# A block of two low-rank-adapter sums around an RWKV layer: fp32r passes for v, a reordered first step, and a last batch handled by tiles

## The chip, the cores and the metric

The kernel runs on one core of a Trainium2 chip. The metric is device time in microseconds (us) of one execution. The engines are PE (TensorE, with its weight loads shown apart as PEld), DVE (VectorE), ACT (ScalarE), POOL (GpSimd) and SP (SyncE, which issues most DMAs). Each engine works through its own list of instructions in order; semaphores order them among each other.

## The reference, cut to what matters

`x` is 8 x 512 x 256 (batches, tokens, channels), fp32.

```python
# W, bias: 8 of 32 adapters, chosen by ids and weighted
def adapters(x):            # one 256 x 256 product, in effect
    return einsum('k,kod,bsd->bso', weights, W[ids], x) + einsum('k,ko->o', weights, b[ids])

x = x + 0.5 * adapters(layernorm0(x))                    # x1
y = layernorm0(x)
# --- RWKV layer on y
h = layernorm(y, ln1_g, ln1_b); hh = time_shift(h)
k = (h*tm_k + hh*(1-tm_k)) @ Wk.T
v = (h*tm_v + hh*(1-tm_v)) @ Wv.T
r = (h*tm_r + hh*(1-tm_r)) @ Wr.T
y = y + (sigmoid(r) * wkv(time_decay, time_first, k, v)) @ Wo.T     # xa
h = layernorm(y, ln2_g, ln2_b); hh = time_shift(h)
kk = square(relu((h*cm_k + hh*(1-cm_k)) @ Wck.T))        # 1024 hidden
y = y + sigmoid((h*cm_r + hh*(1-cm_r)) @ Wcr.T) * (kk @ Wcv.T)
x = x + y                                                # x2
x = x + 0.5 * adapters(layernorm0(x))                    # x3, the output
```

`wkv` is a recurrence over the 512 tokens with a running maximum; per channel it is a ratio of two exponentially decayed sums.

## The kernel before, in words

**Tiles.** A batch has 512 tokens: 4 tiles of 128 tokens. A batch in token layout is a tile [128, 4, 256]; in channel layout it is [128, 2, 512] (2 halves of 128 channels). PSUM is used as four pairs of banks (`pair`, L137); each bank holds 512 fp32 columns. `PAIR` and `PAIR_BUT` (L197, L198) say which pair each product uses, and `take` (L281) makes PE wait until the bank's former content was read.

**Precision.** Two ways of multiplying are used. The products with plain fp32 tiles (k, v and r through `front`, L355; the output product; the channel values) go as fp32. The keys (L384), the gate (L400) and the second adapter product (L310) go as three fp32r passes: both operands are split into a high part (an ACT copy to fp32r) and a rest (a DVE subtraction, `..._lo`), and high by high, high by low and low by high are added up in PSUM.

**Steps.** After a prologue that loads weights, sums up the adapters and takes batch 0 through the first half (time mixing), a loop runs over e = 0 to 7 with f = e + 1. Step e does the second half (channel mixing and the second adapter sum) of batch e, and beside it the first half of batch f. There is no planner: the order on each engine is the order of calls at the ends of the blocks: PE L451 to L500, ACT L686 to L759, DVE L1025 to L1102, POOL L1187 to L1230.

PE in step e: transposes of x1(f) (`turn_x1`), keys 0 to 3, transposes of x2(e-1) (`turn_x2`), k and v of f, keys 4 and 5, r of f, keys 6 and 7, second adapter product of e-1, the gate (L411), half of the values of tile 0 (L423), the output product of f (L306), the other values of tiles 0 and 1, the transposes of the normalized xa(f) (`turn_xa`, L297 `ident,normed`), the values of tiles 2 and 3.

DVE in step e: `value_sum` and statistics of e-1, `mixes(f)` (L848, gives xk and xv), `gate_input_rest(e)` (L977, xcr_lo), `second_rest(e-1)` (L952, x2t_lo), `wkv_exponents(f)` (L864), `wkv_states(f)` (L872) and on to `wkv_gated` (L907, whose product rwkv L917 feeds the output product), `add_second(e-1)` (L1011), `add_first(f+1)` (L809), `add_output(f)` (L919, waits for the output product), statistics, `norm_output(f)` (L930, feeds `turn_xa`), `value_sum(e, 0)` (L987), `norm_first(f+1)`, `mix_ck` (L942), `key_input_rest` (L966), `mix_cr`.

ACT in step e: `h1_of(f)`, `key_relu` and `key_square` of the keys (L614, L622), `gate_input_high` (L597), `x2t_of(e-1)` (L642, the high part of the transposed x2), `scaled_difference(f)` (L661), the exponentials (L668, L681), a table load, logarithm and reciprocal (L633), another table load, the tanh of r (`time_gate`, L656), the last relus and squares, the tanh of the gate (L631), `residual_of(f)` (L604), `stats_x(f+2)` (L530), `h2_of(f)` and its mixes.

POOL in step e: bias for x2 of the second bank (`bias_to_x2(e-1, 1)`, L1181), `mix_r(f)` (L1165), `hold_exponents(f)` (L1167: L1172 for each half and L1171 for the last), after aa is done `bias_to_x(f+1, 0)`, after rwkv is done `bias_to_x(f+1, 1)` (both L1139), `attention_sum(f)` (L1179), small powers (L1119), and `bias_to_x2(e, 0)` at the step's end.

The last batch (LAST = 7) has its second adapter product in two halves of two tiles, L495 to L500.

## Time and profile before

| | |
|---|---|
| median of 3 runs | 445.81 us (445.05 to 447.63) |
| profiled execution, device time | 445.64 us |
| its span, first to last instruction | 443.9 us |
| PE busy | 426.9 us (96%), granted clock 0.996 of full speed |
| DVE busy | 379.4 us (85%) |
| ACT busy | 296.0 us (67%) |
| POOL busy | 180.0 us (41%) |
| DMA moved | 18.51 MB, mostly in the first 33 us |

The span is the time between the first and the last instruction that the profiler saw; the device time of the same execution is 1.7 us more. Busy time is not peak use: matmuls overlap each other, so the time between the starts of two matmuls says what one costs, not its duration. In a timeline each row is one instruction, or several alike back to back (xN), with its start and duration in us, its line, what it writes and reads, and in brackets the idle time of the engine before it and what ended it. One middle step lasts some 47.7 us.

### The profile page before, as it was taken

Reading aid. Unit: us, or ns where it says so; the run is one execution under the profiler, and the core shown is the slowest. Engines: PE = TensorE matmul, PEld = TensorE weight load, DVE = VectorE, ACT = ScalarE, POOL = GpSimd, SP = SyncE. Lnnn points to the kernel's source line nnn. Section 1 sums busy time; section 2 is a strip of 40 time slices with the busy share of each in tenths; the row PEclk is TensorE's granted clock in tenths of the full one; section 3 lists DMA queues with packets and bytes.
Section 4 is the critical chain, followed back from the end, with each engine's and each line's share of the span. In section 5 each row is a group of like instructions: output and inputs, shape, how many; then the busy total and the mean of one; then the engine's idle time right before and its main releaser. Section 6 shows DMA issues by size and latency. Waiting matters only on the chain. (4 is left out here: it accounts for less than half of the span.)

```text
span 443.9 us, 6124 instructions
## 1 busy us (share of the span) xinstructions
PE 426.9 (96%) x2014; PEld 332.6 (75%) x2014; DVE 379.4 (85%) x769; ACT 296.0 (67%) x541; POOL 180.0 (41%) x161
## 2 busy tenths in 40 slices
PE   8989996989999999999999999999999999999995
PEld 8865873568857885698759885888579865988984
DVE  3989989799999899989999999989998999776134
ACT  1158767695789568984888578956894489736400
POOL 1545053626561465427352746156533444042010
PEclk9999998999999999999999999999999999999999
DMA  6990001001000200011001100010001000100101
GB/s 206 390 396 29 1 0 47 1 1 49 1 0 1 83 13 0 0 50 47 1 0 47 49 1 1 0 48 1 0 1 49 2 0 0 49 0 1 48 1 48
DMA packets 15954, 18.51 MB, mean 42 GB/s; under 512 B 1066, under 2 KB 13618, under 8 KB 15922
## 3 DMA queue, kind: packets, MB, share of 16 engines
q1 hardware_dynamic: 14522, 17.05, 10.8%
q10 hardware_dynamic: 1400, 1.07, 0.8%
q8 instruction: 16, 0.26, 0.2%
q14 instruction: 16, 0.13, 0.1%
HBM read 13.92 MB, written 4.19 MB: 41 GB/s over the span
## 5 line engine op out<-in xcount | busy, mean ns | idle before, releaser
L423 PE MATMUL pair<-wcv_sb,kk 128*128 128x256 f32 x512 | 114.3, 379 | 0.0
L423 PEld LDWEIGHTS pair<-wcv_sb,kk 128*128 128x128 f32 x512 | 96.1, 190 | 12.4
L393 PE MATMUL pair<-xck_hi,wck_hi 128*128 128x512 f32 x128 | 58.0, 453 | 0.7 <-ACT kk L620 0.7
L394 PE MATMUL pair<-xck_hi,wck_lo 128*128 128x512 f32 x128 | 50.6, 395 | 0.0
L397 PE MATMUL pair<-xck_lo,wck_hi 128*128 128x512 f32 x128 | 50.6, 395 | 0.0
L1139 POOL TENSOR_TENSOR x2b<-xs,bias_bc 128x512 f32<-128x512 f32 x15 | 25.6, 1706 | 58.1 <-DVE xs L993 58.1
L1139 POOL TENSOR_TENSOR x<-x,bias_bc 128x512 f32<-128x512 f32 x14 | 18.1, 1298 | 63.4 <-DVE rwkv L917 36.3
L620 ACT ACTIVATE kk<-pair 128x512 f32<-128x512 f32 x64 | 36.4, 594 | 8.1 <-PE pair L397 8.1
L564 ACT ACTIVATE h<-pair,vec 128x512 f32<-128x512 f32 x16 | 11.6, 774 | 42.7 <-PE pair L297 42.7
L624 ACT ACTIVATE kk<-kk 128x512 f32<-128x512 f32 x64 | 37.8, 639 | 0.5
L1119 POOL TENSOR_TENSOR rstd_x<-vare_x,nhalf 128x4 f32<-128x4 f32 (+1 forms) x25 | 30.3, 1213 | 17.5 <-DVE vare_x L777 16.2
L1179 POOL TENSOR_TENSOR xs<-x,xa 128x512 f32<-128x512 f32 x16 | 20.5, 1283 | 39.8 <-DVE xa L923 39.6
L1165 POOL TENSOR_TENSOR xr<-xr,h 128x512 f32<-128x512 f32 x16 | 19.4, 1231 | 35.4 <-ACT xr L666 35.4
L393 PEld LDWEIGHTS pair<-xck_hi,wck_hi 128*128 128x128 f32 x128 | 24.1, 188 | 12.0 <-ACT kk L620 4.1
L325 PE MATMUL pair<-xk,wk_sb 128*128 128x512 f32 x64 | 30.6, 623 | 2.4 <-DVE xk L862 2.4
L394 PEld LDWEIGHTS pair<-xck_hi,wck_lo 128*128 128x128 f32 x128 | 24.1, 188 | 7.7 <-issue 3.3
L306 PE MATMUL pair<-wo_sb,rwkv 128*128 128x256 f32 x128 | 29.0, 380 | 0.4 <-issue 0.4
L325 PE MATMUL pair<-xv,wv_sb 128*128 128x512 f32 x64 | 28.8, 592 | 0.0
L325 PE MATMUL pair<-xr,wr_sb 128*128 128x512 f32 x64 | 28.8, 592 | 0.0
L397 PEld LDWEIGHTS pair<-xck_lo,wck_hi 128*128 128x128 f32 x128 | 24.0, 187 | 6.3 <-DVE xck_lo L971 0.4
L306 PEld LDWEIGHTS pair<-wo_sb,rwkv 128*128 128x128 f32 x128 | 24.2, 190 | 4.0 <-issue 0.7
L875 DVE TENSOR_TENSOR_SCAN work<-work 128x512 f32<-128x512 f32 x16 | 19.6, 1226 | 8.0 <-ACT work L679 8.0
(144 smaller groups left out, 1008.6 us busy)
## 6 DMA issues: line engine op xcount, KB each, us to landing
x<-in_x_dram SPq DMA_DIRECT2D x8, 512.0 KB, 3.5
out_dram<-xs SPq DMA_DIRECT2D x16, 256.0 KB, 2.1
xt<-in_xt_dram SPq DMA_DIRECT2D x4, 512.0 KB, 7.8
work<-in_ffn_w_dram ACTq DMA_DIRECT2D x4, 256.0 KB, 4.5
work<-in_ffn_w_dram SPq DMA_DIRECT2D x4, 256.0 KB, 5.0
kk<-in_wck_dram SPq DMA_DIRECT2D x1, 1024.0 KB, 9.8
xs<-in_xt_dram SPq DMA_DIRECT2D x2, 512.0 KB, 10.9
wcv_sb<-in_wcv_dram SPq DMA_DIRECT2D x1, 1024.0 KB, 12.6
```

What stands on the lines that cost most here:

```text
L306: last = nc.tensor.matmul(bank_of(stage, b, i)[:, t * C:(t + 1) * C], src[:, h, tok:tok + P], w[:, h, :], start=h == 0, stop=h == CH - 1)
L325: last = nc.tensor.matmul(bank, w[:, h, o * P:(o + 1) * P], src[:, h, :], start=h == 0, stop=h == CH - 1)
L393: nc.tensor.matmul(key_bank(n), wck_hi[:, h, cols], xck_hi[:, h, :], start=h == 0, stop=False)
L394: nc.tensor.matmul(key_bank(n), wck_lo[:, h, cols], xck_hi[:, h, :], start=False, stop=False)
L397: last = nc.tensor.matmul(key_bank(n), wck_hi[:, h, cols], xck_lo[:, h, :], start=False, stop=h == CH - 1)
L423: last = nc.tensor.matmul(bank_of("kv", e, i)[:, t % TB * C:(t % TB + 1) * C], kk[:, n, tok:tok + P], wcv_sb[:, n, :], start=n == 0, stop= ...
L620: nc.scalar.activation(kk[:, n, :], key_bank(n), ACT.Relu).then_inc(relu_done, 1)
L624: nc.scalar.activation(kk[:, n, :], kk[:, n, :], ACT.Square).then_inc(sq_done, 1)
L875: nc.vector.tensor_tensor_scan(bb[:, h, 1:PAD], eb_s[:, h, 0:T], eb_v[:, h, 0:T], 0.0, ALU.mult, ALU.add).then_inc(bb_done, 1)
L1119: nc.gpsimd.tensor_tensor(dst, src, power, ALU.pow).then_inc(done, 1)
L1139: nc.gpsimd.tensor_tensor(dst, tile, bias_bc[:, :].rearrange("p (a c) -> p a c", a=1).broadcast_to([P, tiles, C]), ALU.add).then_inc(done, 1)
L1179: nc.gpsimd.tensor_tensor(tok_bank(xs[f % 2], i), tok_bank(x1[f % X1], i), tok_bank(xa, i), ALU.add).then_inc(xs_done, 1)
```

## The change

Five things are changed.

1. **v as fp32r.** For f of 1 and more, `front_v` issues per output half 6 fp32r matmuls in place of 2 fp32 ones. The weight is split once (`setup_wv` on ACT, `value_weight_rest` on DVE after `add_output(0)`; the rest lies in the place of wv_sb). The input is split in each step: `value_input_high` on ACT (in the place of `thr`) and `value_input_rest` on DVE (in the place of xv itself). xcr_lo lies in the place of xcr.
2. **Order in the steps.** DVE: `second_rest(e-1)`, `value_input_rest(f)`, `wkv_exponents(f)`, and only then `gate_input_rest(e)`, before `wkv_states(f)`. ACT: the relus 0 to 3 follow each other without squares between them; square 0 comes after `scaled_difference`, squares 1 to 3 after relu 7, squares 4 to 7 behind the gate's tanh and the residual. POOL: `bias_to_x2(e-1, 0)` moves from the end of step e-1 to the place after aa is done, and both `bias_to_x(f+1, .)` come after rwkv is done.
3. **First step.** DVE: x statistics of batch 2 go to ACT (`ON_ACT` 2), `second_weight_rest` and `gate_weight_rest` move behind the mixes. POOL: `attention_sum(0, .)` no longer waits for xck_lo and comes before the powers. ACT: `gate_input_high(0)` comes after relu 3.
4. **The last batch's end.** `LAST_PARTS` cuts the four tiles in parts of 2, 1 and 1. Each part has its own sum, transposes, split, product, addition and store. PE runs part 0's transposes and product between the values of tiles 2 and 3.
5. **Semaphores and banks** that go with it: `x2b_parts` for `x2b_done`, y2 and kv banks of the last batch.

```diff
@@ tensor
             def front_v(f):
-                front("v", f, xv, wv_sb, xv_done, t1_done, vp_ps)
+                if f == 0:
+                    front("v", f, xv, wv_sb, xv_done, t1_done, vp_ps)
+                    return
+                if f == 1:
+                    pe.wait_ge(s_wv_lo, 1)
+                for o in range(CH):
+                    take(pair_of("v", f), o, t1_done, 2 * f + o + 1)
+                    for h in range(CH):
+                        cols = slice(o * P, (o + 1) * P)
+                        if o == 0:
+                            pe.wait_ge(xv_hi_done, 2 * (f - 1) + h + 1)
+                        nc.tensor.matmul(bank_of("v", f, o), wv_hi[:, h, cols], xv_hi[:, h, :], start=h == 0, stop=False)
+                        nc.tensor.matmul(bank_of("v", f, o), wv_lo[:, h, cols], xv_hi[:, h, :], start=False, stop=False)
+                        if o == 0:
+                            pe.wait_ge(xv_lo_done, 2 * (f - 1) + h + 1)
+                        last = nc.tensor.matmul(bank_of("v", f, o), wv_hi[:, h, cols], xv_lo[:, h, :], start=False, stop=h == CH - 1)
+                    last.then_inc(vp_ps, 1)
...
+            last_values(0, 0, range(HB))
+            last_values(0, 1, range(HB))
+            last_values(1, 2, range(HB // 2))
+            last_turn(0)
+            last_values(1, 2, range(HB // 2, HB))
+            last_values(2, 3, range(HB // 2))
+            last_second(0)
+            last_turn(1)
+            last_values(2, 3, range(HB // 2, HB))
+            last_second(1)
+            last_turn(2)
+            last_second(2)
@@ scalar
+            def setup_wv():
+                act.wait_ge(s_wload["wv"], 16)
+                nc.scalar.activation(wv_hi[:, :, :], wv_sb[:, :, :], ACT.Copy).then_inc(s_wv_hi, 1)
+            def value_input_high(f):
+                for h in range(CH):
+                    act.wait_ge(xv_done, 2 * f + h + 1)
+                    if h == 0:
+                        act.wait_ge(gated_done, 2 * (f - 1) + 2)
+                    nc.scalar.activation(xv_hi[:, h, :], xv[:, h, :], ACT.Copy).then_inc(xv_hi_done, 1)
...
             def time_gate(f):
+                act.wait_ge(vp_ps, 2 * f + 2)
...
             keep_first(5)
+            setup_wv()
+            stats_x(2)
             keep_first(6)
...
                 key_relu(e, 0)
-                gate_input_high(e)
-                key_square(e, 0)
+                if e > 0:
+                    gate_input_high(e)
                 key_relu(e, 1)
-                key_square(e, 1)
                 if e == 0:
                     h1_of(f)
                 key_relu(e, 2)
-                key_square(e, 2)
                 key_relu(e, 3)
                 if e == 0:
+                    gate_input_high(e)
                     keep_first(7)
                 if has(e - 1):
                     x2t_of(e - 1)
                 if has(f):
+                    value_input_high(f)
                     scaled_difference(f)
-                key_square(e, 3)
+                key_square(e, 0)
...
+                for n in range(1, HB // 2):
+                    key_square(e, n)
+                channel_gate(e)
+                if has(f):
+                    residual_of(f)
                 for n in range(HB // 2, HB):
                     key_square(e, n)
-                channel_gate(e)
-                if has(f):
-                    residual_of(f)
@@ vector
+            def value_weight_rest():
+                dve.wait_ge(s_wv_hi, 1)
+                dve.wait_ge(vp_ps, CH)
+                nc.vector.tensor_tensor(wv_lo[:, :, :], wv_sb[:, :, :], wv_hi[:, :, :].bitcast(F32), ALU.subtract).then_inc(s_wv_lo, 1)
+            def value_input_rest(f):
+                for h in range(CH):
+                    dve.wait_ge(xv_hi_done, 2 * (f - 1) + h + 1)
+                    nc.vector.tensor_tensor(xv_lo[:, h, :], xv[:, h, :], xv_hi[:, h, :].bitcast(F32), ALU.subtract).then_inc(xv_lo_done, 1)
...
             add_output(0)
+            value_weight_rest()
             norm_output(0)
...
-            second_weight_rest()
-            stats_x(2)
-            gate_weight_rest()
...
                     mixes(f)
+                if has(e - 1) and has(f):
+                    second_rest(e - 1)
+                if has(f):
+                    value_input_rest(f)
+                if e == 0:
+                    second_weight_rest()
+                if has(f):
+                    wkv_exponents(f)
+                if e == 0:
+                    gate_weight_rest()
                 gate_input_rest(e)
                 if has(f):
-                    if has(e - 1):
-                        second_rest(e - 1)
-                    wkv_exponents(f)
                     wkv_states(f)
...
+            last_sum(0)
+            last_stats(0)
+            last_rest(0)
+            last_sum(1)
+            last_stats(1)
+            last_add(0)
+            last_rest(1)
+            last_sum(2)
+            last_stats(2)
+            last_rest(2)
+            last_add(1)
+            last_bias(2)
+            last_add(2)
@@ gpsimd
             hold_exponents(0)
+            attention_sum(0, 0)
+            attention_sum(0, 1)
             inverse_std("xa", 0)
             first_inverses(1)
-            pool.wait_ge(xck_lo_done, CH)
-            attention_sum(0, 0)
-            attention_sum(0, 1)
...
                     hold_exponents(f)
+                if has(e - 1):
+                    if has(f):
+                        pool.wait_ge(aa_done, 2 * f + 2)
+                    bias_to_x2(e - 1, 0)
                 if has(f + 1):
-                    pool.wait_ge(aa_done, 2 * f + 2)
+                    pool.wait_ge(rwkv_done, 2 * f + 2)
                     bias_to_x(f + 1, 0)
-                    pool.wait_ge(rwkv_done, 2 * f + 2)
                     bias_to_x(f + 1, 1)
...
-                bias_to_x2(e, 0)
```

The functions of the end (`last_values`, `last_turn`, `last_second`, `last_high`, `last_rest`, `last_sum`, `last_stats`, `last_bias`, `last_add`) do for part j what `channel_values`, `turn_x2_part`, `second_product_part`, `x2t_part`, `second_rest_part`, `value_sum`, `value_stats`, `bias_of_last` and `add_second` do for a bank of two tiles.

## Rows read from the trace of the kernel before

**Rows 1.** Busy time by stretch: stretch, then us busy (count) per engine, granted clock.
```profile
60.00:80.00 20.00, 15.82 (x60) 10.26 (x59) 18.00 (x39) 14.89 (x25) 10.35 (x9) 0.91 0.08 26
...
180.00:230.00 50.00, 49.85 (x233) 38.23 (x232) 47.05 (x93) 38.49 (x75) 23.76 (x20) 1.00 0.07 22
```

**Rows 2.** Timeline of PE: start, duration (us), engine, line, operation, count [idle before].
```profile
122.86 1.04 PE L297 MATMUL pair<-ident,xs 128*128 128x128 f32 x8
...
218.33 1.04 PE L297 MATMUL pair<-ident,xs 128*128 128x128 f32 x8
...
222.64 3.60 PE L325 MATMUL pair<-xv,wv_sb 128*128 128x512 f32 x8
...
226.30 0.39 PE L394 MATMUL pair<-xck_hi,wck_lo 128*128 128x512 f32 x1
...
226.53 0.39 PE L397 MATMUL pair<-xck_lo,wck_hi 128*128 128x512 f32 x1
...
237.97 0.28 PE L411 MATMUL pair<-wcr_hi,xcr_hi 128*128 128x256 f32 x1
...
251.17 1.38 PE L297 MATMUL pair<-ident,normed 128*128 128x128 f32 x8
```

**Rows 3.** Timeline of VectorE (DVE) over one middle step.
```profile
205.94 1.37 DVE L844 TENSOR_SCALAR normed<-x,mv_x,rboth 128x256 f32<-128x256 f32 x4
...
208.67 2.25 DVE L971 TENSOR_TENSOR xck_lo<-xk,xck_hi 128x512 fp32r<-128x512 f32 x2
...
218.74 1.29 DVE L982 TENSOR_TENSOR xcr_lo<-xcr,xcr_hi 128x512 fp32r<-128x512 f32 x2
...
221.15 1.22 DVE L867 TENSOR_TENSOR_SCAN work<-decay,pair 128x512 f32<-128x512 f32 x1
...
227.75 1.23 DVE L875 TENSOR_TENSOR_SCAN work<-work 128x512 f32<-128x512 f32 x1 [0.28 <-ACT work L679]
...
239.07 1.28 DVE L917 TENSOR_TENSOR rwkv<-work 128x512 f32<-128x512 f32 x2
...
244.53 0.69 DVE L923 TENSOR_TENSOR xa<-xa,pair 128x512 f32<-128x512 f32 x1 [1.03 <-PE pair L306]
...
246.19 0.69 DVE L923 TENSOR_TENSOR xa<-xa,pair 128x512 f32<-128x512 f32 x1 [0.18 <-PE pair L306]
```

**Rows 4.** Timeline of ScalarE (ACT) over the same step.
```profile
219.02 1.08 ACT L647 ACTIVATE x2t_hi<-pair 128x512 fp32r<-128x512 f32 x2
...
227.08 0.63 ACT L679 ACTIVATE work<-work 128x512 f32<-128x512 f32 x1 [0.17 <-POOL work L1171]
...
236.12 1.10 ACT L620 ACTIVATE kk<-pair 128x512 f32<-128x512 f32 x2
```

**Rows 5.** Timeline of GpSimd (POOL) over the same step.
```profile
207.21 2.55 POOL L1139 TENSOR_TENSOR x2b<-xs,bias_bc 128x512 f32<-128x512 f32 x1
...
220.79 2.32 POOL L1165 TENSOR_TENSOR xr<-xr,h 128x512 f32<-128x512 f32 x2 [4.34 <-ACT xr L666]
...
225.04 2.01 POOL L1171 TENSOR_SCALAR work<-work,decay 128x512 f32<-128x512 f32 x1 [0.28 <-DVE work L870]
...
240.43 1.27 POOL L1139 TENSOR_TENSOR x<-x,bias_bc 128x512 f32<-128x512 f32 x1 [6.05 <-DVE rwkv L917]
```

**Rows 6.** Timelines of DVE, PE and POOL in the first step.
```profile
64.90 3.32 DVE L844 TENSOR_SCALAR normed<-x,mv_x,rboth 128x256 f32<-128x256 f32 x4
...
75.32 5.36 PE L325 MATMUL pair<-xk,wk_sb 128*128 128x512 f32 x8 [2.39 <-DVE xk L862]
...
76.82 3.15 POOL L1165 TENSOR_TENSOR xr<-xr,h 128x512 f32<-128x512 f32 x2 [3.27 <-ACT xr L666]
...
98.13 2.68 DVE L824 SCALAR_TENSOR_TENSOR x<-y1s,rstd_x,x 128x256 f32<-128x256 f32 x4
```

**Rows 7.** Timelines of PE and DVE at the end of the last batch.
```profile
420.13 10.52 PE L423 MATMUL pair<-wcv_sb,kk 128*128 128x256 f32 x48
...
440.40 0.88 DVE L1016 SCALAR_TENSOR_TENSOR xs<-pair,rstd_x,x2b 128x256 f32<-128x256 f32 x2 [0.59 <-POOL rstd_x L1119]
```

More of the change, by code:

```diff
@@ L272, in _ @@
                 store(e - 1)
[L273 to L275 removed]
+            for j in range(len(LAST_PARTS)):
+                sp.wait_ge(x3_done, 2 * LAST + j + 1)
+                sp.dma_start(some_tiles(tok_dram(out, LAST), j), some_tiles(xs[LAST % 2], j)).then_inc(stored[LAST % 2], 16)
+            sp.wait_ge(stored[(LAST - 1) % 2], 16 * BANKS * (B // 2))
+            sp.wait_ge(stored[LAST % 2], 16 * (BANKS * (B // 2 - 1) + len(LAST_PARTS)))
         @block.tensor
@@ L308, in to_tokens, with three_passes, second_tokens @@
                     last.then_inc(filled, 1)
-            def second_tokens(b, part=range(BANKS)):
-                for i in part:
+            def three_passes(dst, t, own_hi, own_lo, w_hi, w_lo):
+                tok = slice(t * P, (t + 1) * P)
+                passes = [(own_hi[:, h, tok], w[:, h, :]) for h in range(CH) for w in (w_hi, w_lo)]
+                passes += [(own_lo[:, h, tok], w_hi[:, h, :]) for h in range(CH)]
+                for j, (own, other) in enumerate(passes):
+                    last = nc.tensor.matmul(dst, own, other, start=j == 0, stop=j == len(passes) - 1)
+                return last
+            def second_tokens(b):
+                for i in range(BANKS):
                     take(pair_of("y2", b), i, x3_done, 2 * b + i + 1)
                     for t in range(TB):
-                        tok = (i * TB + t) * P
-                        passes = [(x2t_hi[:, h, tok:tok + P], w[:, h, :]) for h in range(CH) for w in (ffn_hi, ffn_lo)]
-                        passes += [(x2t_lo[:, h, tok:tok + P], ffn_hi[:, h, :]) for h in range(CH)]
-                        for j, (own, other) in enumerate(passes):
-                            last = nc.tensor.matmul(bank_of("y2", b, i)[:, t * C:(t + 1) * C], own, other,
-                                                    start=j == 0, stop=j == len(passes) - 1)
+                        last = three_passes(bank_of("y2", b, i)[:, t * C:(t + 1) * C], i * TB + t, x2t_hi, x2t_lo, ffn_hi, ffn_lo)
                     last.then_inc(y2_ps, 1)
@@ L406, in channel_gate @@
                     for t in range(TB):
-                        tok = (i * TB + t) * P
-                        passes = [(xcr_hi[:, h, tok:tok + P], w[:, h, :]) for h in range(CH) for w in (wcr_hi, wcr_lo)]
-                        passes += [(xcr_lo[:, h, tok:tok + P], wcr_hi[:, h, :]) for h in range(CH)]
-                        for j, (own, other) in enumerate(passes):
-                            last = nc.tensor.matmul(bank_of("cr", e, i)[:, t * C:(t + 1) * C], own, other, start=j == 0, stop=j == len(passes) - 1)
+                        last = three_passes(bank_of("cr", e, i)[:, t * C:(t + 1) * C], i * TB + t, xcr_hi, xcr_lo, wcr_hi, wcr_lo)
                     last.then_inc(cr_ps, 1)
@@ L745, in _ @@
                 key_relu(e, 7)
-                for n in range(HB // 2, HB):
+                for n in range(1, HB // 2):
                     key_square(e, n)
@@ L750, in _ @@
                     residual_of(f)
+                for n in range(HB // 2, HB):
+                    key_square(e, n)
                 if has(f + 2):
@@ L757, in _ @@
                     past_cr(f)
-            for i in range(BANKS):
-                x2t_part(LAST, i)
+            for j in range(len(LAST_PARTS)):
+                last_high(j)
         @block.vector
```

160 lines of the change are left out of this document (103 added, 57 removed).

## The prediction

> **What bounds the kernel now.** I read busy time by stretch first. In a middle stretch of 50 us PE is busy 49.85 and DVE 47.05, ACT and POOL far less; only between 60 and 80 us does PE fall to 15.82 of 20, at a granted clock of 0.91 [rows 1]. So PE bounds, DVE is close behind, and the first step has a hole. The timeline of PE gives the step: the transposes of x2 start at 122.86 and, two steps on, at 218.33, so a step is 47.73 us [rows 2]. Seven of them and a prologue make the span, so 0.1 us per step is worth more than most single edits. PE has one small stall in each step: the eight transposes of normed take 1.38 us where those of xs take 1.04 [rows 2]; they wait for DVE's norm_output. DVE waits for PE at add_output, 1.03 us for the first bank and 0.18 for the second [rows 3]. These 1.03 us are all the room that DVE has there: what delays it by more delays the transposes and so the step.
>
> The sum is made against the profiled execution, 445.64 us (span 443.9 and 1.7 around it); the median shown is 0.17 above it.
>
> **v as three fp32r passes.** Removed per step: fp32 matmuls that hold PE 3.43 us (3.60 with the last one's drain) [rows 2]. Added: 12 fp32r matmuls of 128x512, 0.233 us from start to start (226.30 to 226.53) [rows 2], 2.80 us. PE saves 0.63 a step. With the squares out from between the first relus, key 3 no longer waits for relu 1, which I put at 0.15 (it started that much off its beat). PE's own path: 0.78 shorter.
>
> Added on ACT: two copies, 1.08 us the pair as for x2t_hi [rows 4]. Added on DVE: two subtractions, 1.2 us as for xcr_lo [rows 3]. Writing a rest in the place of its own input has no row; I price it as xcr_lo (bounds: 1.2 and, if slower like a blocked xck_lo, 2.2). The weight's split is once: 0.6 us on ACT in an idle time, 0.6 on DVE before norm_output(0), where DVE waits for POOL; I allow 0.3.
>
> **Where this lands in a middle step.** The new order makes DVE wait for ACT. Transposes start at 218.18 (0.15 early). x2t_hi's first half is ready at about 219.4, DVE has its mixes behind it by then (the moved gate_input_rest no longer fills the time), and does second_rest. Both halves of xv_hi follow on ACT until 221.1, so value_input_rest ends at 222.0 and the first scan, at 221.15 before [rows 3], starts 0.8 later. PE wants xv_lo from 222.6 on, so v itself does not wait. gate_input_rest then takes 1.2 us between the scans of k and wkv_states, mostly time in which DVE waits for exponentials (0.73 and 0.28 before): the second L875, at 227.75, starts 0.9 later. Nothing waits from there to rwkv: 239.07 becomes 240.0, ending at 241.2. Now the moved POOL work: both bias_to_x start after rwkv and take 1.27 each [rows 5], until 243.9. The first step shows what DVE does behind such a wait: four additions (L824) that span 2.68 us [rows 6]. Its last two end at 244.8, so add_output starts at 244.8 in place of 244.53, its second half at about 246.2 in place of 246.19 [rows 3]. norm_output, and with it the transposes, come when they did. **So PE's 0.78 us is turned into a longer stall at turn_xa**: the middle steps (e = 1 to 5) gain 0, between 0 and 0.1 each.
>
> Moving bias_to_x2 off the step's end undoes a collision: there it took 2.55 us instead of 1.27 [rows 5], and the two xck_lo subtractions 2.25 instead of 1.3 [rows 3]. DVE gets 0.95 back, but spends it waiting: for kv of the second bank (its end is PE's), then for x2t_hi. I count 0. If this cover is gone it is worth up to 0.9 a step.
>
> A second new wait is at the gate: it needs relu 6 (bank), which moves with the exponentials from 236.12 [rows 4] to 236.9, done at 237.5; PE arrives at 237.97 - 0.78 = 237.2 and waits 0.3. Behind it stand the values and the output product. The squares 4 to 7 come behind tanh and residual: last one at about 245.5, wanted by PE at 246.2, so nothing. In the last batch they follow tanh at 0.55 each while PE takes 0.43 per block, which just fits; bound 0.3.
>
> Step 6 has no batch 8: DVE has no add_first, PE's path decides, and it gains 0.78 less the 0.3 at the gate, 0.5. Step 7 gains the 0.15 at key 3.
>
> **First step.** norm_first(1) took 3.32 us, against 1.37 for the same four in the middle [rows 3, 6], as POOL's attention sums lay on it; these now lie beside add_output(0). And mixes(1) no longer stand behind ffn_lo, the statistics of batch 2 and wcr_lo. By the chain (keys 0 and 1, transposes, h1, mixes) xk is ready at 71.2, and the k product, which waited 2.39 us and began at 75.32 [rows 6], starts 4 us early. It took 5.36 against 3.60 for v: it began at the lower clock, and without the hole that 1.76 goes. PE is then 6 us ahead, but what follows hangs on DVE and ACT: scans at 76.0 (3.0 early), and with wcr_lo and xcr_lo before the states the second L875 is 2.3 early; relu 6 and the gate are 3 early; then POOL's two bias additions stand bare before add_first(2), since there is no add_second yet, and add_output(1) comes 2.1 early. I take 2.1. Bounds: 1.0 and 3.2 (the gate's). The statistics of batch 2 cost ACT 3.7 us in an idle time of 5.6 before keep_first(6).
>
> **The end.** From 420.13 the values cost 0.216 us each (10.52 for 48) [rows 7]: tiles 0 and 1 are done at 427.05, x2 of part 0 at 428.65; PE fills with half of tile 2, transposes, goes on to 430.95 and 432.7, product 0 until 434.15, transposes 1, values until 436.1. Then the bare chain of one tile, its operations at half their size: sum and addition 0.9, transposes 0.3, copy 0.5, rest 0.5, product 1.0, addition 0.5: 439.8, where the last L1016 ended at 441.28 [rows 7]. 1.5 gained; bounds 0.8 (small operations cost more than half) and 1.8 (a shorter store).
>
> **Sum.** 2.1 + 0 + 0.5 + 0.15 + 1.5 = 4.25: 445.64 - 4.25 = 441.4, as a median **441.5 us**; own range 439.5 to 443.5.
>
> **Rival 1, all of PE's gain shows.** If DVE comes to add_output 0.5 to 1 earlier than I work out, because it spends the 0.95 from the collision well, PE's path decides: first step 3.2, 6 x 0.78 = 4.7, and 1.65 at the end, 9.55: 436.2. For it: DVE's total work per step grows by only 0.25. Against: it is the places of the waits that count. 0.17.
>
> **Rival 2, slower: POOL and DVE lock each other out behind the scans of k.** POOL's additions in the first step took 3.15 us for two, started 0.3 after the xcr_lo pair, where the middle ones take 2.32 [rows 5, 6]; and bias_to_x2 against xck_lo cost both [rows 3, 5]. The change puts the xcr_lo pair right behind L870 of the second half, whose end also releases POOL's L1171 (225.04, 2.01 us [rows 5]). DVE starts 0.2 before it, so POOL is held for the rest of the pair, about 1.0; mix_r, later itself by 1.1, can push the pair by 0.2 more. On L1171 hang ACT's last exponential (it waits for POOL already, 0.17 [rows 4]), the second L875 (0.28), relu 4 and relu 6. The second L875 is then 2.0 late and not 0.9; gate 0.7 late; add_output's second half at 247.35, 1.15 late. Price: 5 x 1.15 = 5.8, step 6 loses 0.7, the first step gains 1.0 only, the end 1.65 as before: +3.8, 449.6. It decides the sign from 0.85 a step on. Against it: L875 also reads two SBUF tiles beside L1171 and took 1.23, so not every pair collides, and no row has a POOL TENSOR_SCALAR of this size beside such a subtraction. 0.25.
>
> The Trainium skill (SBUF — State Buffer, Who interferes with whom) says that a DVE tensor_tensor with both inputs in SBUF and a GpSimd operation that reads SBUF take turns, the first one holding the port for its whole instruction. By that rule the pair and L1171 collide as in this rival, and the time would be its 449.6; the rows on xck_lo agree with it, the L875 row doesn't show it.
>
> **Rival 3, the first step's order doesn't bring it forward** (h1 or xv_hi of batch 1 late behind keep_first(7) on ACT): first step 0, the rest 2.15: 443.7. 0.08. My forecast: 0.50.
>
> **The numbers.** A measurement of this kernel tells about 0.5% (2.2 us) from no change: faster is below 443.6, slower above 448.0. The forecast lies below except for 0.03 in the wide part of its bounds, rival 1 wholly, rival 3 mostly between (0.07, and 0.01 below), and of rival 2 mild forms lie between (0.02): faster 0.65, same 0.12, slower 0.23. With rival 1 and rival 2 of both signs, the range reaches from 436.0 to 449.8.
>
> **What would show it.** Right: step of 47.6 to 47.8 with the transposes of normed stalled about 1 us behind DVE; DVE idle before x2t_lo; DVE's L824 longer, behind POOL's additions; k of batch 1 at 71 at full clock; last L1016 ending 1.5 earlier. Rival 1: step of 46.9 to 47.2. Rival 2: L1171 of 3 us or L982 of over 2 for the pair, L875 behind a long wait, step over 48.5. It would be wrong at its root if PE's v took more than 3 us, or if PE waited before v.

## The result, and the profile after

| | before | changed |
|---|---|---|
| median, same chip | 445.94 us (445.05 to 447.63, 4 runs) | 451.58 us (450.81 to 451.91, 4 runs) |
| span of the profiled execution | 443.9 us | 450.1 us |
| transposes of x2 of batch 0 start | 122.86 | 124.64 |
| step (mean of the five from batch 0 to batch 5) | 47.72 | 48.79 |
| batch 5's transposes of x2 to the start of the last values | 58.65 | 59.15 |
| start of the last values to the end of the last addition | 21.15 | 20.14 |

The ratio is 1.0123 [1.0103, 1.0142]: the change makes the kernel slower by 1.2%, 5.6 us. By the table the span grew by 1.8 in the first step, 5 x 1.07 = 5.3 in the next five and 0.5 in step 6; it shrank by 1.0 at the end of the last batch, and by 0.4 in what follows the last addition (447.86 to 450.1 in place of 441.28 to 443.9: the last store moves one tile and not two). The sum is +6.2.

First the busy time by stretch; the columns are those of [rows 1]. The first row is of the kernel before, the other two of the changed one.

```profile
80.00:100.00 20.00, 18.42 (x77) 12.59 (x76) 18.94 (x27) 18.22 (x31) 7.87 (x5) 1.00 0.00 1
...
80.00:100.00 20.00, 13.47 (x51) 10.05 (x51) 18.51 (x26) 15.34 (x26) 8.07 (x5) 0.83 0.00 1
180.00:230.00 50.00, 48.50 (x235) 38.61 (x234) 47.69 (x95) 38.68 (x76) 24.00 (x21) 1.00 0.07 22
```

PE had 49.85 of 50 busy in the middle, now it has 48.50, at full clock: it no longer bounds the step. POOL is busier (24.00 for 23.76) although no work was added to it. From 80 to 100 us PE works 13.47 of 20 at a granted clock of 0.83, where it worked 18.42 at full clock.

Now the timeline of DVE in the step that answers to [rows 3].

```profile
223.41 1.29 DVE L1051 TENSOR_TENSOR x2t_lo<-pair,x2t_hi 128x512 fp32r<-128x512 f32 x2 [0.91 <-ACT x2t_hi L738]
224.61 1.28 DVE L1076 TENSOR_TENSOR xv_lo<-xv,xv_hi 128x512 fp32r<-128x512 f32 x2
225.81 1.22 DVE L963 TENSOR_TENSOR_SCAN work<-decay,pair 128x512 f32<-128x512 f32 x1
...
229.52 1.29 DVE L1085 TENSOR_TENSOR xcr_lo<-xcr,xcr_hi 128x512 fp32r<-128x512 f32 x2
230.73 1.63 DVE L971 TENSOR_TENSOR_SCAN work<-work 128x512 f32<-128x512 f32 x1
...
233.30 1.23 DVE L971 TENSOR_TENSOR_SCAN work<-work 128x512 f32<-128x512 f32 x1 [0.37 <-ACT work L771]
...
247.40 1.37 DVE L920 SCALAR_TENSOR_TENSOR x<-y1s,rstd_x,x 128x256 f32<-128x256 f32 x1
...
249.89 0.67 DVE L1019 TENSOR_TENSOR xa<-xa,pair 128x512 f32<-128x512 f32 x1
```

And ACT and POOL beside it.

```profile
223.74 1.16 ACT L615 ACTIVATE xv_hi<-xv 128x512 fp32r<-128x512 f32 x2
224.78 1.34 ACT L758 ACTIVATE xr<-xr,vec 128x512 f32<-128x512 f32 x2
...
232.64 0.63 ACT L771 ACTIVATE work<-work 128x512 f32<-128x512 f32 x1 [1.05 <-POOL work L1308]
```

```profile
225.59 2.50 POOL L1302 TENSOR_TENSOR xr<-xr,h 128x512 f32<-128x512 f32 x2 [5.47 <-ACT xr L758]
...
229.71 2.90 POOL L1308 TENSOR_SCALAR work<-work,decay 128x512 f32<-128x512 f32 x1
...
245.99 2.50 POOL L1276 TENSOR_TENSOR x<-x,bias_bc 128x512 f32<-128x512 f32 x2 [6.05 <-DVE rwkv L1013]
```

PE at the gate of the same step:

```profile
242.42 0.36 PE L353 MATMUL pair<-wcr_hi,xcr_hi 128*128 128x256 f32 x1 [1.03 <-ACT kk L711]
```

L1308 is the old L1171, which took 2.01 [rows 5]. It starts 0.19 after the xcr_lo pair and takes 2.90. ACT waits 1.05 for it where it waited 0.17 [rows 4], the second L971 (old L875) waits behind that, and DVE comes to add_output so late that PE's output product is long there: the wait of 1.03 of [rows 3] is gone. Counted from the step's transposes of x2 (222.09), the second L971 starts 11.21 later, where it was 9.42 (227.75 - 218.33).

There is a second place of this kind. Both of POOL's bias additions now follow rwkv, from 245.99 to 248.49. The first of DVE's four L920 (old L824) starts at 247.40, while the second bias addition runs, and takes 1.37; the other three take 0.47 each, as all four did in this step before (the four spanned 1.66; now they span 2.56). The half that the first L920 reads was ready, since POOL's first addition had ended.

This is the first step, in the timelines of DVE, POOL and PE.

```profile
74.46 1.29 DVE L1076 TENSOR_TENSOR xv_lo<-xv,xv_hi 128x512 fp32r<-128x512 f32 x2 [1.31 <-ACT xv_hi L615]
75.67 1.80 DVE L1046 TENSOR_TENSOR ffn_lo<-ffn_t,ffn_hi 128x512 fp32r<-128x512 f32 x1
77.39 1.21 DVE L963 TENSOR_TENSOR_SCAN work<-decay,pair 128x512 f32<-128x512 f32 x1
```

```profile
75.63 2.79 POOL L1302 TENSOR_TENSOR xr<-xr,h 128x512 f32<-128x512 f32 x2 [8.48 <-ACT xr L758]
...
81.28 2.91 POOL L1308 TENSOR_SCALAR work<-work,decay 128x512 f32<-128x512 f32 x1 [0.27 <-DVE work L966]
```

```profile
94.17 0.55 PE L353 MATMUL pair<-wcr_hi,xcr_hi 128*128 128x256 f32 x1 [3.85 <-ACT kk L711]
94.52 0.41 PE L353 MATMUL pair<-wcr_lo,xcr_hi 128*128 128x256 f32 x1
...
99.42 2.15 PE L475 MATMUL pair<-wcv_sb,kk 128*128 128x256 f32 x8
...
110.05 1.38 PE L334 MATMUL pair<-ident,normed 128*128 128x128 f32 x8
```

The gate of batch 0 starts only 0.54 earlier than before (94.17 against 94.71), after PE idled for 3.85, and then runs at the lower of the two clocks: 94.17 to 99.42 is 5.25 us, where before it took 2.92. The transposes of normed follow at 110.05 in place of 107.99.

The end, PE and then DVE:

```profile
427.72 8.80 PE L490 MATMUL pair<-wcv_sb,kk 128*128 128x256 f32 x40
...
444.92 0.41 PE L505 MATMUL pair<-ident,xs 128*128 128x128 f32 x2 [0.35 <-DVE xs L1113]
446.26 0.39 PE L353 MATMUL pair<-ffn_hi,x2t_hi 128*128 128x256 f32 x1 [0.93 <-DVE x2t_lo L1055]
```

```profile
444.35 0.42 DVE L1113 TENSOR_TENSOR xs<-xs,thc 128x256 f32<-128x256 f32 x1
...
445.49 0.15 DVE L873 TENSOR_SCALAR vare_x<-mv_x 128x1 f32<-128x1 f32 x1
445.79 0.42 DVE L1055 TENSOR_TENSOR x2t_lo<-pair,x2t_hi 128x256 fp32r<-128x256 f32 x1
...
447.38 0.48 DVE L1140 SCALAR_TENSOR_TENSOR xs<-pair,rstd_x,x2b 128x256 f32<-128x256 f32 x1 [0.44 <-PE pair L353]
```

### The profile page after: what moved, and what is told of

Same layout as the page of the kernel before. It is cut to its first block and busy times, and to the rows that moved or that the text cites. A ratio compares the mean times of both kernels' runs of the same rounds, so it can differ in the third digit from the quotient of the medians.

```text
span 450.1 us, 6236 instructions
## 1 busy us (share of the span) xinstructions
PE 424.7 (94%) x2042; PEld 340.1 (76%) x2042; DVE 388.0 (86%) x779; ACT 306.5 (68%) x573; POOL 182.2 (40%) x164
## 3 DMA queue, kind: packets, MB, share of 16 engines
q10 hardware_dynamic: 1400, 1.07, 0.8%
## 5 line engine op out<-in xcount | busy, mean ns | idle before, releaser
L475 PE MATMUL pair<-wcv_sb,kk 128*128 128x256 f32 x448 | 100.4, 380 | 0.0
L475 PEld LDWEIGHTS pair<-wcv_sb,kk 128*128 128x128 f32 x448 | 84.3, 191 | 10.9
L1276 POOL TENSOR_TENSOR x2b<-xs,bias_bc 128x512 f32<-128x512 f32 (+1 forms) x16 | 20.2, 1263 | 97.5 <-DVE xs L1096 48.6
L449 PE MATMUL pair<-xck_hi,wck_hi 128*128 128x512 f32 x128 | 52.2, 408 | 2.7 <-ACT kk L711 2.7
L453 PE MATMUL pair<-xck_lo,wck_hi 128*128 128x512 f32 x128 | 50.6, 396 | 0.0
L715 ACT ACTIVATE kk<-kk 128x512 f32<-128x512 f32 x64 | 36.0, 632 | 0.0
L1256 POOL TENSOR_TENSOR rstd_x<-vare_x,nhalf 128x4 f32<-128x4 f32 (+2 forms) x26 | 30.1, 1160 | 9.3 <-DVE vare_x L873 7.8
L365 PE MATMUL pair<-xk,wk_sb 128*128 128x512 f32 x64 | 29.0, 595 | 0.6 <-DVE xk L958 0.6
L453 PEld LDWEIGHTS pair<-xck_lo,wck_hi 128*128 128x128 f32 x128 | 24.0, 187 | 6.3 <-DVE xck_lo L1066 0.4
L353 PE MATMUL pair<-wcr_hi,xcr_hi 128*128 128x256 f32 x64 | 18.4, 307 | 10.1 <-ACT kk L711 10.1
L1309 POOL TENSOR_SCALAR work<-work,lowest 128x512 f32<-128x512 f32 x16 | 25.2, 1577 | 1.0 <-DVE work L966 1.0
```

The costliest lines, as they stand in the source:

```text
L353: last = nc.tensor.matmul(dst, own, other, start=j == 0, stop=j == len(passes) - 1)
L365: last = nc.tensor.matmul(bank, w[:, h, o * P:(o + 1) * P], src[:, h, :], start=h == 0, stop=h == CH - 1)
L449: nc.tensor.matmul(key_bank(n), wck_hi[:, h, cols], xck_hi[:, h, :], start=h == 0, stop=False)
L453: last = nc.tensor.matmul(key_bank(n), wck_hi[:, h, cols], xck_lo[:, h, :], start=False, stop=h == CH - 1)
L475: last = nc.tensor.matmul(bank_of("kv", e, i)[:, t % TB * C:(t % TB + 1) * C], kk[:, n, tok:tok + P], wcv_sb[:, n, :], start=n == 0, stop= ...
L715: nc.scalar.activation(kk[:, n, :], kk[:, n, :], ACT.Square).then_inc(sq_done, 1)
```

## The experiments

The theory after the result: DVE's xcr_lo pair and POOL's L1308 shut each other out ("the lock"), and v as fp32r costs more on ACT and DVE than it saves on PE. The rivals: the lock shows in a duration but costs the step nothing; PE still bounds; the clock alone makes the first step late. All kernels, with the start of batch 0's transposes of x2, the mean step over the next five, and POOL's last-exponent operation (L1308) in the step from 180 to 236 us:

| kernel | median us | ratio to before | batch 0 at | step | L1308 |
|---|---|---|---|---|---|
| before | 445.94 | | 122.86 | 47.72 | 2.01 |
| changed | 451.58 | 1.0123 [1.0103, 1.0142] | 124.64 | 48.79 | 2.90 |
| e1, gate's rest ahead of second's | 446.28 | 1.0011 [1.0001, 1.0020] | 122.42 | 48.10 | 2.01 |
| e2, one input from PSUM | 445.64 | 0.9990 [0.9978, 1.0002] | 123.86 | 47.87 | 2.01 |
| e3, PE kept busy before the gate | 450.28 | 1.0103 [1.0086, 1.0120] | 122.95 | 48.78 | 2.90 |
| e4, v as fp32 | 441.27 | 0.9911 [0.9886, 0.9935] | 118.72 | 47.86 | 2.90 |
| e5, e4 and e1 together | 440.93 | 0.9906 [0.9884, 0.9927] | 121.36 | 47.51 | 2.01 |
| e6, no rest of v on DVE | 450.27 | 1.0117 [1.0090, 1.0144] | 122.95 | 48.89 | 3.29 |
| e7, v without its third pass | 449.95 | 1.0109 [1.0081, 1.0138] | 123.14 | 48.78 | 2.90 |
| e8, no high part of v on ACT | 459.59 | 1.0316 [1.0295, 1.0338] | 120.81 | 50.70 | 2.90 |
| e9, neither | 442.02 | 0.9927 [0.9905, 0.9949] | 119.68 | 47.82 | 2.90 |
| e10, neither, and e1's order | 437.61 | 0.9805 [0.9778, 0.9833] | 121.70 | 46.94 | 2.01 |
| e11, e4 with e1's order from batch 1 on | 439.76 | 0.9874 [0.9850, 0.9897] | 119.22 | 47.51 | 2.01 |

The last three columns are read from one profiled execution each. PE's granted clock from 80 to 100 us differs among these executions, from 1.00 (before, e4) over 0.91 (e1, e3, e8, e9, e11) to 0.83 (changed, e2, e5, e6, e7, e10), so a difference in the column "batch 0 at" holds the clock as well as the edit. From 180 to 230 us all have the full clock.

**e1_gate_rest_first.** The same operations; the pair is moved away from L1308.

```diff
                 if has(f):
                     mixes(f)
+                gate_input_rest(e)
                 if has(e - 1) and has(f):
                     second_rest(e - 1)
...
                     gate_weight_rest()
-                gate_input_rest(e)
```

> The changed kernel with one edit: in every step DVE subtracts xcr_lo before x2t_lo, and no longer behind the scans of k. Lock theory (DVE's two-SBUF-input subtraction holds POOL's L1308 back): L1308 falls from 2.9 to 2.0 us in the middle steps, x2t_lo starts 0.2 later, the second L971 0.65 earlier relative to the transposes of x2, the step falls from 48.73 to about 48.1, six steps give 3.9 and the first step 0.5: about 447.2 us. Rival (DVE simply has too much work, the place of the pair is of no account): the step stays at 48.7 and the time at 451.6.

Measured: step 48.10 and L1308 2.01, as expected, and 5.3 us faster than the changed kernel. The first step gained 2.2 where I expected 0.5, part of it by the clock (0.91 against 0.83).

**e2_one_sbuf_input.** The pair stays where it is and as large as it is; its second input comes from PSUM (the bank of v), so the low part is not the rest of xcr.

```diff
-                    nc.vector.tensor_tensor(xcr_lo[:, h, :], xcr[:, h, :], xcr_hi[:, h, :].bitcast(F32), ...)
+                    other = xcr_hi[:, h, :].bitcast(F32)
+                    if has(f + 1):
+                        dve.wait_ge(vp_ps, 2 * (f + 1) + h + 1)
+                        other = bank_of("v", f + 1, h)
+                    nc.vector.tensor_tensor(xcr_lo[:, h, :], xcr[:, h, :], other, ...)
```

> The changed kernel with the subtraction for xcr_lo in its new place, but its second input read from PSUM (the bank of v) instead of xcr_hi in SBUF; the gate's low part is then not the rest of xcr. Same DVE time. Lock theory: with one SBUF input it holds nothing, L1308 falls from 2.9 to 2.0 us, ACT's wait for it from 1.05 to about 0.2, the step to about 47.9, the time to about 446.5. Rival (POOL is late because the order itself makes it late): L1308 stays at 2.9 and the step at 48.7.

The timelines of DVE and POOL of e2 in the same step:

```profile
226.98 1.28 DVE L1089 TENSOR_TENSOR xcr_lo<-xcr,pair 128x512 fp32r<-128x512 f32 x2
228.18 1.22 DVE L971 TENSOR_TENSOR_SCAN work<-work 128x512 f32<-128x512 f32 x1
```

```profile
227.16 2.01 POOL L1312 TENSOR_SCALAR work<-work,decay 128x512 f32<-128x512 f32 x1
```

The two operations lie side by side as in the changed kernel (POOL starts 0.18 later), and neither is lengthened: 2.01 and not 2.90 on POOL, and the scan behind takes 1.22 and not 1.63. So it is the second SBUF input of the pair that locks, not the place or the amount. The step falls by 0.92, which is the price of this lock in the changed kernel.

**e3_warm_before_gate.** Sixteen fp32 products of the identity, which nobody reads, ahead of the gate of batch 0.

```diff
                     second_product(e - 1)
+                if e == 0:
+                    pe.wait_ge(q_done, 2 * f + 1)
+                    warm(2, 16)
                 channel_gate(e)
```

> The changed kernel with 16 extra 128x128 fp32 matmuls of the identity into a free bank before the gate of the first step, where PE idles 3.85 us (some 3.5 us of work). Theory: the hole costs only through the clock behind it; gate and first values run at full clock, 2.84 us for the gate in place of 5.25, and the time falls by about 2.3 us to 449.3; the steps stay at 48.73. Rival (DVE and ACT set the end of the first step, PE's clock is of no account): the time stays at 451.6.

```profile
91.30 4.00 PE L326 MATMUL pair<-ident 128*128 128x128 f32 x32
95.06 0.37 PE L353 MATMUL pair<-wcr_hi,xcr_hi 128*128 128x256 f32 x1
95.26 0.28 PE L353 MATMUL pair<-wcr_lo,xcr_hi 128*128 128x256 f32 x1
```

The gate now runs at the full clock (0.28 for a matmul that took 0.41), batch 0 comes 1.7 earlier, the step is untouched. The median gains 1.3 where I expected 2.3: the keys just ahead of it ran at the lower clock here (L453 at 88.38 shows 0.57, those after it 0.63), which they did not in the changed kernel, so the added products began late and the gate itself starts at 95.06, 0.89 later than there. The clock is a part of the first step's loss, and only of that.

**e4_v_fp32.** v through `front` for all batches, without its copies, subtractions and weight split.

```diff
-                if f == 0:
+                if True:
                     front("v", f, xv, wv_sb, xv_done, t1_done, vp_ps)
                     return
...
-            setup_wv()
...
-                    value_input_high(f)
...
-            value_weight_rest()
...
-                    value_input_rest(f)
```

> The changed kernel with v as plain fp32 again (no split of weight or input, no copies on ACT, no subtractions on DVE); all else as changed. Theory (in this order DVE and ACT bound, PE's saving on v is not on the path): although PE works 0.63 us more per step, the first scan of k starts 0.8 earlier, the step falls from 48.73 to about 47.9 and the time to about 446. Rival (PE bounds): the step rises by 0.63 and the time to about 455.5.

The step came as expected, although L1308 still takes 2.90; the first step gained far more. DVE, and the gate on PE, in the first step of e4:

```profile
72.40 0.68 DVE L1044 TENSOR_TENSOR ffn_lo<-ffn_t,ffn_hi 128x512 fp32r<-128x512 f32 x1
73.23 1.22 DVE L961 TENSOR_TENSOR_SCAN work<-decay,pair 128x512 f32<-128x512 f32 x1 [0.15 <-PE pair L365]
```

```profile
90.46 0.36 PE L353 MATMUL pair<-wcr_hi,xcr_hi 128*128 128x256 f32 x1 [3.09 <-ACT kk L711]
90.65 0.28 PE L353 MATMUL pair<-wcr_lo,xcr_hi 128*128 128x256 f32 x1
```

The first scan starts at 73.23, 4.16 before the 77.39 of the changed kernel, and the gate comes 3.71 earlier. It follows a wait of 3.09 in place of 3.85 and runs at the full clock: 90.46 to 93.37, 2.91 us against 5.25. These 3.71 and 2.34 make up the 5.9 by which batch 0 comes earlier. The 2.34 is the clock's, and not every execution of e4 need have it: the mean granted clock of its four executions was 0.992 to 0.998, and the profiled one had the 0.998. By spans, before to e4 is -5.1 and e4 to the changed kernel +11.3; by medians it is -4.7 and +10.3. In this order of work v's parts cost more than the whole loss, and the rest of the change is a gain.

**e5_fp32_gate_rest_first.** e4 with e1's order.

> The kernel with v as plain fp32 (e4_v_fp32) still had POOL's L1303 at 2.90 us and a step of 47.80. Here the gate's low part also goes ahead of the second product's, as in e1_gate_rest_first, so that pair no longer runs beside L1303. Theory (v's three extra parts and the lock are two separate costs, and with v as fp32 PE is again what bounds a step): L1303 falls to 2.0, the step falls only to 47.6-47.75, because PE then has no slack left, and the time is 440.3-441.2 us. Rival (the lock costs a step the same 0.7-0.9 us with any v): step 46.9-47.1, time 436-437.

The step is 47.51, a little under my range; PE is busy 49.88 of 50 between 180 and 230 us, so PE bounds again, and the lock cost only 0.35 here; I read this as PE standing close behind it. Batch 0 comes 2.6 later than in e4 (clock 0.83 from 80 to 100 us, against 1.00), which eats the gain.

**e6_no_v_low_part.**

```diff
-                        if o == 0:
-                            pe.wait_ge(xv_lo_done, 2 * (f - 1) + h + 1)
-                        last = nc.tensor.matmul(bank_of("v", f, o), wv_hi[:, h, cols], xv_lo[:, h, :], ...)
+                        last = nc.tensor.matmul(bank_of("v", f, o), wv_hi[:, h, cols], xv_hi[:, h, :], ...)
...
-                    value_input_rest(f)
```

> Left out: v's input has no low part; VectorE's two subtractions are gone and TensorE's third pass reads the high part again, so TensorE has the same number of fp32r passes as in the changed kernel and ScalarE the same copies. Theory (v's price is on VectorE, two subtractions a step ahead of the scans): the step falls from 48.73 to 47.7-48.0, and the first step's next attention transposes come 1.5-4 us earlier than 110.05, time 443-446. Rival (the price is ScalarE's copies or TensorE's order): the step stays at 48.6-48.8, time about 451.

My theory missed. DVE has 1.2 us less to do, and the step stays (48.89). The timelines of DVE and POOL:

```profile
227.26 1.29 DVE L1083 TENSOR_TENSOR xcr_lo<-xcr,xcr_hi 128x512 fp32r<-128x512 f32 x2
228.46 1.22 DVE L969 TENSOR_TENSOR_SCAN work<-work 128x512 f32<-128x512 f32 x1
...
232.11 1.22 DVE L969 TENSOR_TENSOR_SCAN work<-work 128x512 f32<-128x512 f32 x1 [1.85 <-ACT work L769]
```

```profile
224.25 2.33 POOL L1298 TENSOR_TENSOR xr<-xr,h 128x512 f32<-128x512 f32 x2 [5.45 <-ACT xr L756]
...
228.12 3.29 POOL L1304 TENSOR_SCALAR work<-work,decay 128x512 f32<-128x512 f32 x1
```

POOL's chain is as late as before: its mix follows ACT's scaling of xr, which stands behind the copies to xv_hi. What DVE saved it spends waiting: 1.85 before the second scan in place of 0.37. L1304 (the changed kernel's L1308) takes 3.29; beside it lie the end of the pair and then the scan, and I read this as being shut out by both, which is argued and not shown. So two chains lead to the second scan, and v's extra work lies on both.

**e7_no_third_pass.** `wv_lo` by `xv_hi` is left out.

> Left out: the pass of v with the weight's low part, 4 matmuls a batch, 4 x 0.23 = 0.93 us of TensorE's time in every step; all else as in the changed kernel. Theory (TensorE is not what bounds a step of the changed kernel, VectorE's chain is): the step stays at 48.6-48.75 and the time at 450.5-451.6. Rival (TensorE still bounds and the lock only adds on top): the step falls to 47.8-48.0 and the time to 445-446.

The step is 48.78, as expected: with 0.93 us taken from PE it gains nothing. PE does not bound the changed kernel's step. Batch 0 came 1.5 earlier, which is why the median, 449.95, lies a little under my range.

**e8_no_v_copy.** The other chain alone: PE and DVE take xcr_hi where they took xv_hi (xcr_hi and the rest xv - xcr_hi still add up to xv).

```diff
-                            pe.wait_ge(xv_hi_done, 2 * (f - 1) + h + 1)
-                        nc.tensor.matmul(bank_of("v", f, o), wv_hi[:, h, cols], xv_hi[:, h, :], ...)
-                        nc.tensor.matmul(bank_of("v", f, o), wv_lo[:, h, cols], xv_hi[:, h, :], ...)
+                            pe.wait_ge(xcr_hi_done, 2 * (f - 1) + h + 1)
+                        nc.tensor.matmul(bank_of("v", f, o), wv_hi[:, h, cols], xcr_hi[:, h, :], ...)
+                        nc.tensor.matmul(bank_of("v", f, o), wv_lo[:, h, cols], xcr_hi[:, h, :], ...)
...
-                    value_input_high(f)
...
-                    nc.vector.tensor_tensor(xv_lo[:, h, :], xv[:, h, :], xv_hi[:, h, :].bitcast(F32), ...)
+                    nc.vector.tensor_tensor(xv_lo[:, h, :], xv[:, h, :], xcr_hi[:, h, :].bitcast(F32), ...)
```

> Left out: ScalarE's two copies to xv_hi (1.16 us a step, ahead of the scaling L758 that POOL's mix waits for); TensorE's passes and VectorE's subtraction read xcr_hi in their place, so both have as much to do as in the changed kernel, and v is another number. Theory (v's extra work lies on two chains side by side that meet at POOL's L1308: the copy delays POOL's mix by 1.03, the subtraction delays the scans by 0.9-1.2, so that taking one away gives nothing, as e6_no_v_low_part showed for the other): step 48.65-48.8, time 450-451.5. Rival (the copy alone is the price): step 47.8, time 446.

Neither theory nor rival: the step rose to 50.70. DVE and POOL:

```profile
224.73 3.25 DVE L1076 TENSOR_TENSOR xv_lo<-xv,xcr_hi 128x512 fp32r<-128x512 f32 x2
```

```profile
224.66 2.77 POOL L1302 TENSOR_TENSOR xr<-xr,h 128x512 f32<-128x512 f32 x2 [4.43 <-ACT xr L758]
```

POOL's mix, no longer held up by the copies, starts 0.07 before DVE's xv_lo pair, and now it is DVE that is shut out: 3.25 us for a pair that took 1.28. In the changed kernel the copies had kept the two apart. In each of these rows the one that starts second is held.

**e9_no_v_copy_no_rest.** Both gone; PE's three passes read xcr_hi, so v is another product of the same size.

```diff
-                        nc.tensor.matmul(bank_of("v", f, o), wv_hi[:, h, cols], xv_hi[:, h, :], ...)
+                        nc.tensor.matmul(bank_of("v", f, o), wv_hi[:, h, cols], xcr_hi[:, h, :], ...)
...
-                        last = nc.tensor.matmul(bank_of("v", f, o), wv_hi[:, h, cols], xv_lo[:, h, :], ...)
+                        last = nc.tensor.matmul(bank_of("v", f, o), wv_hi[:, h, cols], xcr_hi[:, h, :], ...)
...
-                    value_input_high(f)
...
-                    value_input_rest(f)
```

> Left out: both, ScalarE's copies and VectorE's subtractions for v; TensorE still makes its three fp32r passes, from xcr_hi. VectorE, ScalarE and POOL then have what they have with v as fp32, only TensorE has 0.63 us less. Theory: the step falls by 0.9 to 47.8-47.9, that of e4_v_fp32, because the lock at L1308 and not TensorE sets it, and the time is 441-443. Rival (TensorE's smaller work now shows): step 47.2-47.4.

As expected, 47.82: the copies and subtractions together cost 0.97 a step and, with batch 0 at 119.68 in place of 124.64, 5.0 in the first, a part of which is the clock's (0.91 against 0.83 from 80 to 100 us). PE's shorter v is still hidden by the lock (e4, with the longer v, has 47.86).

**e10_no_v_parts_gate_rest_first.** e9 with e1's order.

> As e9_no_v_copy_no_rest, with the gate's low part ahead of the second product's, so without the lock. Against e5_fp32_gate_rest_first (step 47.49, 440.9 us) only TensorE's passes differ. Theory: nothing is left that covers TensorE, and its 0.63 us show in part or whole: step 46.85-47.2, time 437-439. Rival (VectorE's 47.4 busy of 50 bounds there): step 47.4-47.5, time 440-441.

As expected: 46.94 against e5's 47.51. With nothing left to cover it, 0.57 of PE's 0.63 us show.

**e11_fp32_two_orders.** The version that keeps what pays: the new first step, the end by tiles, v as fp32, and the gate's rest ahead of the second's once the first step is over.

```diff
                 if has(f):
                     mixes(f)
+                if e > 0:
+                    gate_input_rest(e)
...
                 if e == 0:
                     gate_weight_rest()
-                gate_input_rest(e)
+                    gate_input_rest(e)
```

> v as fp32; the gate's low part behind the exponents in the first step as in the changed kernel, and ahead of the second product's low part in all later ones. e4_v_fp32 had the early first step (xs transposes of batch 0 at 118.7, step 47.86), e5_fp32_gate_rest_first the shorter steps (121.4, step 47.49). Theory (the two add): xs transposes at 118.7, step 47.5, time 441.3 - 5 x 0.37 = 439.3 us (438.7-439.9). Rival (steps 2 and on give back in their first what the order gains): 441.

```profile
80.00:100.00 20.00, 16.93 (x74) 13.39 (x73) 17.20 (x27) 17.45 (x33) 5.32 (x5) 0.91 0.00 0
180.00:230.00 50.00, 49.88 (x234) 38.60 (x234) 47.66 (x95) 39.03 (x76) 22.84 (x20) 1.00 0.07 22
```

439.76 us, ratio 0.9874 [0.9850, 0.9897] to the kernel before: the two gains add up, and it beats both kernels. The first step has the same order as e4's, but a clock of 0.91 where e4 had 1.00, and batch 0 comes 0.5 later; the program up to there is the same, so I know of no cause in it.

## Why the prediction was wrong

The forecast was 441.5 us and the range ended at 449.8; the kernel takes 451.58. Rival 2 (449.6, a chance of 0.25) was the right mechanism in the middle steps and came out too mild in the first, where it still had a gain of 1.0 and the measurement has a loss of 1.8.

**PE's v.** Right: it is 0.63 shorter, and e10 against e5 shows 0.57 a step where nothing covers it.

**The middle steps.** The step that failed is "So PE's 0.78 us is turned into a longer stall at turn_xa: the middle steps gain 0". Two terms of it were too small. The larger one is "the second L875, at 227.75, starts 0.9 later". Against the step's own transposes, 0.15 earlier in the forecast, that is 1.05; it starts 1.79 later. The missing 0.74 is the lock: I had put gate_input_rest into "mostly time in which DVE waits for exponentials" without counting that its pair lengthens the POOL operation from which the last of these exponentials is made. e1, with the pair out of the way, has the second scan 1.10 later than before, close to my 1.05. e2 puts the price of the lock at 0.92 a step.

The smaller one lies behind rwkv. The forecast lets DVE's additions end 3.6 after rwkv (241.2 to 244.8); they end 4.05 after it (245.91 to 249.96). I took the 2.68 of the first step [rows 6] for a wait for POOL's result; in the middle step it is the first L920 that takes 1.37 for 0.47 beside POOL's second bias addition, both with two SBUF inputs. All runs of the changed order have it in this step (1.36 to 1.38), so none shows its price, and that it is the same lock is argued from the rows. It may be why e1 and e2, with L1308 at 2.01, still have steps of 48.10 and 47.87 and not 47.7.

Add_output's second half was to be at 246.2, 28.0 after the transposes of x2 (27.86 before); it is at 251.26, 29.17 after. These 1.3 exceed the wait of 0.18 that DVE had there, and the step is 1.07 longer. PE's wait at the gate, forecast as 0.3, is 1.03, as relu 6 hangs on the same exponentials; it does not set the step, since DVE finds the output product ready at 249.89.

Rival 2 had 1.15 for the step and about 3 us for L1308 (2.90). That its 1.15 lies so near to 1.07 is partly luck: it had the second scan 2.15 later against the transposes, where it is 1.79, and nothing for the first L920 beyond the forecast. Of its two arguments against itself, one holds (a scan beside the old L1171 took no longer); the other, that no row had such a POOL operation beside such a subtraction, should have weighed less than the row that did show a lock, the 2.25 for the xck_lo pair beside 2.55 for bias_to_x2 [rows 3, 5].

The Trainium skill (SBUF — State Buffer, Who interferes with whom) states that a DVE operation with two SBUF inputs and a GpSimd operation that reads SBUF take turns on the port, the first one holding it for its whole instruction. The traces agree for the subtractions: 2.90 with the second input in SBUF and 2.01 with it in PSUM. By that rule the time was rival 2's 449.6; 451.58 was measured.

**The collision at the step's end** went as forecast: xck_lo takes 1.35 in place of 2.25, and the gain disappears in waits.

**Writing a rest over its own input** cost nothing extra: 1.28 for the pair, the lower bound.

**The first step.** Forecast -2.1, bounds -1.0 and -3.2; measured +2.1 at the transposes of normed. "k of batch 1 at 71" was nearly right (71.88, at the full clock). "Scans at 76.0" failed: 77.39. ACT's copies to xv_hi came behind two other pairs, and DVE waited 1.31 for them (the mechanism of rival 3, to which I gave 0.08); then ffn_lo fell beside POOL's mix and took 1.80 for 0.68. Then the lock held L1308 (2.91), so that the gate was 0.54 early and not 3; PE, forecast to be 6 us ahead, waited 2.68 for a relu ahead of the last keys (87.28) and 3.85 ahead of the gate. And the sum held no fall of the clock at the gate: I priced its matmuls as before, and they took 5.25 in place of 2.92. Without v's parts (e4) the first step gains 4.1 at batch 0's transposes of x2, more than I gave it, so the reordering itself was underrated (in an execution whose clock stayed up).

**Step 6** was to gain 0.5 and **step 7** 0.15; together they lost 0.5, since step 6 has the same lock.

**The end.** Forecast -1.5, bounds -0.8 and -1.8; measured -1.0, with another 0.4 by the shorter store. Everything up to 440.13 (the product of part 0) goes by the forecast. The values then end 16.14 after their start (443.86), 0.17 later than forecast, and the bare chain of the last tile takes 4.00 (to 447.86) in place of 3.7. Its term "transposes 0.3, copy 0.5, rest 0.5" was right: from 444.92 to the product at 446.26 it is 1.34. What was too small is "sum and addition 0.9", 1.06 from 443.86 to 444.92, and the product's 1.0, which is 1.12 until the addition at 447.38; the addition took 0.48 for 0.5. The statistics on DVE end at 445.64 and did not hold up the rest, which starts at 445.79.

## What to carry to other kernels

An fp32r pass is cheaper on PE, but its operand has to be split each time. Count the copy and the subtraction on the two engines that make them, and follow each to the point where their chains meet: taking away one of two parallel costs (e6, e8) gained nothing or lost, taking both (e9) gained 1 us a step. When a DVE operation with two SBUF inputs is moved, look at what POOL does in the same microsecond, and if there is a choice let one input be in PSUM. In a kernel that is full on its first engine and nearly full on its second, work moved from the first to the second is not free because it fits the busy time; it is free only if it lies in a wait.

## What the runs showed of the hardware

The lock works both ways, and in these rows the engine that started second was held, with less than 0.2 us between the starts. POOL's TENSOR_SCALAR of 128x512 took 2.01 with no subtraction pair beside it, 2.90 when it started 0.19 after a DVE pair, and 3.29 when the end of the pair and a scan over SBUF lay beside it; the pair of DVE took 3.25 in place of 1.28 when POOL's addition of two SBUF tiles started 0.07 ahead of it. In the timelines these waits lie inside the durations, not in the idle time before them, so they do not show as waits.

Not every overlap costs. That the scan had a part in the 3.29 is argued, and one row of the kernel before speaks against it: a scan with two SBUF inputs lay wholly inside POOL's L1171 (225.04 to 227.05, 2.01 us [rows 5]), and neither was longer than elsewhere.

```profile
225.66 1.23 DVE L875 TENSOR_TENSOR_SCAN work<-work 128x512 f32<-128x512 f32 x1 [0.73 <-ACT work L679]
```

When PE's clock fell near the gate of batch 0 does not follow from the wait ahead of the gate alone. The gate began at the full clock after a wait of 3.09 (e4) and at the lower one after 3.85 (changed kernel, with another wait of 2.68 ahead of the keys at 87.28). But it began at the lower one after 2.93 in e5, and at the full one after 3.72 in e9, where the clock fell 1.0 us later, while PE was working:

```profile
90.72 0.55 PE L353 MATMUL pair<-wcr_hi,xcr_hi 128*128 128x256 f32 x1 [2.93 <-ACT kk L711]
```

```profile
90.29 0.36 PE L353 MATMUL pair<-wcr_hi,xcr_hi 128*128 128x256 f32 x1 [3.72 <-ACT kk L710]
...
91.31 0.41 PE L353 MATMUL pair<-wcr_hi,xcr_hi 128*128 128x256 f32 x1
```

Each of these is a reading of one execution, and what decides it stays open.
